# Halving the weighted expert products by PSUM bank, with their own semaphores and new issue orders, in a fused spiking-mixer and expert kernel

## The chip, the cores and the metric

One core of a Trainium2 chip runs the whole program. The metric is the device time of one execution in microseconds. The kernel before was timed three times and profiled once; the profile is one more execution of the same program.

## What is computed

The input x is 4 sequences of 2048 tokens with 256 channels. Two sandwiched sublayers are added to it:

```
x = x + layernorm(attn(layernorm(x)))     # attn: time mix, then channel mix, each followed by LIF spikes
x = x + layernorm(experts(layernorm(x)))

time_mix:    k, v, r = shifted mixes of x times Wk, Wv, Wr;  y = sigmoid(r) * wkv(decay, k, v) @ Wo    # a recurrence over tokens
channel_mix: sigmoid(xr @ Wr) * (square(relu(xk @ Wk)) @ Wv)                                        # hidden size 1024
experts:     t = (x @ Wm + bm) as 8 heads of 32;  w = softmax(t @ expert_emb), the 2 largest of 16 kept
             eo[e] = gelu(t @ W1[e] + b1[e]) @ W2[e] + b2[e];   out = sum over e of w[e] * eo[e], times Wo, plus bo
```

All 16 experts are computed for every head; the router's weights are zero for the experts that are not chosen. Everything is fp32 (the first expert layer in fp32r).

## The kernel before

The tokens go in 16 chunks of 128 tokens of all 4 sequences, so each chunk is 512 columns. Three chunks are under way at once: the time mix of chunk n, the channel mix, projection and routing of chunk n-1, the experts of chunk n-2, and the output of chunk n-3 (`tail`). Each engine's work is cut into labelled steps by generators (`yield "c3"`), and one hand-kept order of labels sets how the generators are interleaved. `run(order, ...)` goes through the order on every engine, and an engine does those steps that it has. `FIRST`, `FILL1` and `FILL2` fill the pipeline, `MERGED` is the body of the loop over n from 3 to 15 (13 iterations), `DRAIN1`, `DRAIN2` and `TAIL` empty it. Within an engine the order is strict: a step that waits holds all steps behind it. Across engines only semaphores order the work.

The experts take 64 turns a chunk (4 pairs of heads times 16 experts). The labels that matter here:

- `l0`..`l63` (TensorE, L1141): the first layer of a turn, two matmuls into one of two PSUM tiles `hp`. `l` of turn i waits for the Gelu of turn i-2.
- `e0`..`e63` (ScalarE, L581): Gelu of `hp` into a slot of `g`, 128x1024.
- `y0`/`y0_`..`y15`/`y15_` (TensorE, L1161): the second layer of a unit of 4 turns. `rp` is one PSUM tile of two banks; `y3` fills bank 0 with 4 matmuls, `y3_` fills bank 1 (8 records each in the trace, since an fp32 matmul is two passes). The trace has 16 rows for a whole unit and 8 for a half.
- `c0`..`c15` (VectorE, L984): the weighted product of a unit, `cw = (rp + b2) * wbs`, both banks in one instruction of 128x1024. It waits for `l2_ps`, which the last matmul of `y3_` raises, and for the weights `wbs`, which SyncE broadcasts from DRAM into one of two buffers (`w0`..`w15`, four DMAs each). `y4` waits for `c3` (semaphore `c_ok`) because it overwrites `rp`; `w5` waits for `c3` because it overwrites its buffer.
- `q0`, `q1` (TensorE, L1126): the sum of 8 units of `cw` into bank 0 or 1 of `rp`; `cb0`, `cb1` (ScalarE) copy it out. `y8` waits for `cb0`.

The steps of the mixes that the new orders move:

- `r`, `r_` (TensorE, L1050 with `wr`): the two halves of the receptance product, into the PSUM tile `mp`; `re` (ScalarE, L531): Tanh of it. `ex` and `ex2` (ScalarE, L525, L526, L535): exponentials of the recurrence. Gelu and Exp lie in different table sets, so a change between them costs an `ACT_TABLE_LOAD`.
- `o`, `dl`, `pq`, `nm`, `y` (VectorE, L813 to L851): the recurrence. `pq` needs the exponentials of `ex`, `nm` those of `ex2`. `y` holds the reciprocal of 128x1024.
- `gt`, `li2`, `ap3`, `ap4`, `fl2` (VectorE, L891 to L913): gate, spikes and normalisation of the channel mix. `gt` needs all of `kv`..`kv3` (TensorE, L1090). `fl2` needs `ft2` (TensorE, L1096), a transpose of one column. `t4` (TensorE, L1037) turns the normalised tokens, `yt` (ScalarE) copies them, `pj`, `pj_` (TensorE, L1050 with `wm`) project them, `th` (ScalarE) and `tl0`, `tl1` (VectorE, L922) split the result, `lg`, `rb`, `rc`, `rd` (VectorE, L935 to L969) route, `wT` (TensorE, L1118) turns the weights.
- `sp0`, `sp1` (SyncE, L323): 16 DMAs each that bring the projected tokens to `ts`. `fl`, `d2`, `mx2` (VectorE): end of the time mix, after `ft` (TensorE).

Of the kernel before, what the change touches and what calls it, by code (L numbers as in the profile page):

```python
# [38 lines left out]
MERGED = """l0 e0 l1 e1 w0 q1 l2 cb1 l3 e2 r2 r2_ e3 l4 e4 l5 xl out e5 rr w1 z l6 l7 n5 e6 f0 st0 f0_ g0 e7 l8 xb y0 y0_ fz  # L39
sm0 e8 f1 l9 s0 c0 e9 ap0 l10 f1_ l11 y1 y1_ g1 e10 f2 e11 c1 l12 l13 f2_ e12 e13 l14 g2 w2 l15 e14 y2 e15 w3  # L40
y2_ t1 at st c2 d1 l16 mxk l17 ct y3 y3_ f3 e16 e17 l18 l19 c3 e18 f3_ e19 s1 g3 l20 w4 l21 y4 w5 mxv y4_ k s2
e20 l22 e21 l23 k_ e22 mxr e23 l24 c4 l25 ke e24 y5 y5_ e25 kv w6 l26 l27 e26 kv1 l28 e27 l29 kv2 e28 s3 e29 l30
l31 kv3 e30 o c5 l32 dl y6 e31 y6_ gt v e32 l33 l34 w7 c6 e33 v_ e34 l35 li2 xf ap3 ve l36 ap4 y7 e35 ex y7_ r
ft2 l37 c7 w8 q0 e36 l38 fl2 e37 l39 r_ cb0 pq e38 y8 e39 y8_ re w9 ex2 l40 e40 c8 y9 y9_ nm l41 c9 l42 e41 e42
l43 e43 w10 l44 l45 e44 y10 e45 l46 y10_ l47 e46 l48 e47 t4 y c10 l49 e48 sm1 yt w11 l50 xs e49 pj e50 l51 pj_
l52 e51 th l53 tl0 y11 y11_ e52 e53 tl1 c11 lg l54 y12 y12_ l55 e54 l56 ra e55 w12 u rb u_ e56 l57 e57 l58 c12
y13 rc l59 e58 y13_ l60 e59 w13 l61 c13 e60 y14 e61 l62 l63 e62 sp0 w14 rd li y14_ c14 e63 wT y15 wc w15 y15_
c15 ft ws fl d2 mx2 sp1""".split()
# [5 lines left out]
FILL2 = """w0 l0 e0 l1 e1 r2 l2 e2 l3 r2_ e3 l4 l5 e4 y0 w1 y0_ e5 rr l6 e6 l7 f0 l8 c0 e7 l9 e8 f0_ e9 l10 g0 l11 e10 w2
y1 y1_ f1 l12 e11 l13 f1_ c1 e12 e13 y2 y2_ l14 l15 g1 e14 e15 f2 xl l16 l17 f2_ e16 l18 e17 st0 sm0 c2 l19 y3
g2 e18 y3_ e19 ap0 t1 w3 l20 s0 at c3 l21 d1 e20 e21 w4 ct mxk y4 y4_ l22 l23 w5 e22 f3 c4 e23 f3_ l24 l25 g3
e24 y5 y5_ mxv k s1 e25 l26 l27 c5 e26 k_ e27 l28 s2 y6 ke w6 y6_ kv l29 e28 e29 kv1 mxr l30 s3 l31 kv2 e30 kv3
c6 xf e31 o dl gt l32 l33 e32 e33 y7 v l34 w7 e34 l35 v_ li2 l36 ap3 ap4 e35 ve y7_ ft2 c7 ex r l37 e36 q0 l38
fl2 e37 pq l39 cb0 r_ y8 w8 e38 e39 y8_ re w9 t4 c8 xs l40 ex2 e40 y9 l41 sm1 y9_ e41 l42 l43 e42 e43 nm l44 l45
e44 e45 l46 yt w10 c9 y y10 l47 y10_ e46 l48 pj e47 l49 c10 e48 l50 e49 l51 e50 w11 pj_ l52 y11 w12 th y11_ tl0  # L60
tl1 e51 c11 e52 lg l53 e53 l54 y12 y12_ ra w13 u rb l55 e54 u_ l56 c12 rc e55 l57 y13 e56 l58 e57 e58 l59 y13_
e59 l60 sp0 c13 l61 e60 w14 y14 l62 e61 e62 li l63 rd e63 y14_ wT c14 y15 w15 wc ws y15_ sp1 c15 ft fl d2 mx2""".split()
DRAIN1 = """l0 l1 e0 e1 q1 cb1 l2 l3 e2 out l4 e3 l5 r2 e4 w0 l6 e5 e6 r2_ l7 l8 z y0 y0_ rr e7 f0 w1 c0 l9 e8 f0_ e9 l10
l11 g0 y1 y1_ c1 e10 l12 e11 f1 l13 e12 l14 e13 f1_ e14 l15 w2 l16 y2 g1 y2_ w3 f2 e15 e16 s0 n5 l17 l18 e17 c2
e18 f2_ l19 l20 g2 y3 y3_ c3 e19 f3 e20 xb l21 s1 e21 l22 f3_ e22 l23 y4 w4 g3 y4_ e23 kv l24 e24 c4 l25 w5 e25
y5 y5_ l26 s2 c5 w6 e26 l27 kv1 e27 fz l28 st l29 y6 e28 y6_ e29 l30 e30 l31 e31 kv2 l32 s3 l33 e32 c6 kv3 w7 gt
xf l34 e33 e34 l35 y7 e35 y7_ l36 l37 e36 c7 li2 w8 q0 ft2 e37 l38 ap3 ap4 l39 w9 cb0 y8 e38 y8_ fl2 l40 e39 l41
c8 t4 e40 l42 y9 y9_ e41 c9 l43 e42 yt l44 xs pj e43 pj_ e44 th tl0 l45 l46 e45 y10 y10_ e46 l47 w10 c10 tl1 l48
lg e47 w11 l49 e48 l50 e49 l51 y11 y11_ e50 e51 sp0 w12 c11 ra l52 l53 rb e52 y12 y12_ l54 e53 e54 l55 l56 w13
e55 l57 e56 c12 e57 y13 l58 l59 y13_ e58 e59 l60 rc e60 l61 w14 c13 y14 e61 l62 rd l63 e62 y14_ wT c14 e63 w15  # L70
y15 y15_ wc c15 ws sp1""".split()
DRAIN2 = """l0 l1 q1 e0 e1 cb1 l2 w0 e2 l3 w1 out l4 z e3 l5 xb e4 y0 l6 n5 e5 l7 e6 e7 y0_ c0 l8 w2 l9 y1 e8 l10 e9 e10 l11
y1_ l12 e11 c1 l13 e12 e13 y2 l14 e14 l15 y2_ w3 e15 c2 l16 l17 e16 w4 fz st e17 y3 l18 e18 l19 y3_ c3 w5 e19
l20 l21 y4 e20 e21 l22 l23 y4_ e22 c4 e23 l24 e24 l25 y5 e25 l26 l27 y5_ e26 e27 l28 l29 e28 e29 c5 y6 l30 w6
l31 e30 y6_ e31 c6 l32 l33 e32 y7 l34 e33 w7 y7_ c7 e34 l35 e35 l36 e36 q0 l37 l38 w8 cb0 e37 y8 l39 w9 y8_ c8
e38 e39 l40 l41 e40 e41 y9 l42 e42 l43 w10 y9_ c9 e43 l44 l45 y10 e44 l46 e45 l47 e46 y10_ e47 c10 l48 l49 e48
y11 e49 l50 e50 l51 e51 y11_ w11 l52 c11 l53 y12 e52 e53 w12 l54 l55 w13 e54 y12_ c12 e55 l56 e56 l57 e57 y13
# [1143 lines left out]
```

## Time and profile before

| | before |
|---|---|
| median of 3 runs | 2293.56 us (2291.15 to 2296.54) |
| the profiled execution, own time | 2291.39 us |
| its span from the first to the last instruction | 2289.6 us |
| mean granted TensorE clock | 0.982 |
| TensorE matmul busy | 2099.3 us (92%) |
| ScalarE busy | 1515.1 us (66%) |
| VectorE busy | 1448.3 us (63%) |

The busy times are unions of the instructions' spans in one execution. Matmuls are pipelined, so a busy TensorE is not one that works at its peak; where its pace matters, the starts of matmuls are compared. The execution's own time is 1.8 us above its span.

### The profile page before, as it was taken

The numbers are of one execution on the slowest core, as the hardware profiler recorded it, in microseconds if no ns is written. First come the engines' busy times: TensorE is split into PE (matmuls) and PEld (weight loads), VectorE is DVE, ScalarE is ACT, GpSimd is POOL, SyncE is SP. The second block draws the span as 40 slices with busy tenths as digits, with TensorE's granted clock in tenths as the row PEclk, the third lists the DMA queues.
The fourth block names the chain that finished last, engine by engine and source line by source line (L and its number), as shares of the span: only waits on it lengthen the run. The fifth ranks groups of instructions, "written<-read, shape, count | busy, mean of one in ns | idle before, by whom it ended". The sixth has DMA issues, their size and how long they took to land. (4 is left out here: it accounts for less than half of the span.)

```text
span 2289.6 us, 31300 instructions
## 1 busy us (share of the span) xinstructions
PE 2099.3 (92%) x9824; PEld 938.9 (41%) x9824; DVE 1448.3 (63%) x1956; ACT 1515.1 (66%) x1546; POOL 213.2 (9%) x333
## 2 busy tenths in 40 slices
...
GB/s 104 10 37 97 65 125 83 112 95 84 132 72 117 82 109 107 76 130 65 133 83 104 112 74 126 69 135 75 94 120 64 142 64 126 81 99 108 120 134 83
DMA packets 119698, 220.26 MB, mean 96 GB/s; under 512 B 34496, under 2 KB 64064, under 8 KB 119616
## 3 DMA queue, kind: packets, MB, share of 16 engines
...
## 5 line engine op out<-in xcount | busy, mean ns | idle before, releaser
L581 ACT ACTIVATE g<-hp,b1t 128x1024 f32<-128x1024 f32 x1024 | 1089.8, 1112 | 491.0 <-PE hp L1141 412.1
L1141 PE MATMUL hp<-ts,w1s 128*128 128x512 f32 x2048 | 738.5, 471 | 26.4 <-ACT g L581 22.9
L1161 PE MATMUL rp<-g,w 128*32 128x512 f32 x4096 | 509.0, 604 | 47.1 <-DVE cw L984 46.2
L984 DVE SCALAR_TENSOR_TENSOR cw<-rp,b2t,wbs 128x1024 f32<-128x1024 f32 x256 | 328.1, 1282 | 324.4 <-PE rp L1161 241.0
L1141 PEld LDWEIGHTS hp<-ts,w1s 128*128 128x128 f32 x2048 | 358.7, 190 | 403.1 <-issue 190.8
L1050 PE MATMUL mp<-s,fwk 128*128 128x512 f32 x512 | 244.1, 605 | 5.9 <-ACT AT L502 2.4
L1090 PE MATMUL mp<-c,fwv 128*128 128x512 f32 x512 | 231.1, 595 | 1.2 <-ACT s L518 1.2
L1161 PEld LDWEIGHTS rp<-g,w 128*32 128x32 f32 x4096 | 102.1, 109 | 287.5 <-issue 224.1
L1050 PEld LDWEIGHTS mp<-s,fwk 128*128 128x128 f32 x512 | 93.7, 191 | 121.3 <-issue 98.1
L1090 PEld LDWEIGHTS mp<-c,fwv 128*128 128x128 f32 x512 | 95.8, 190 | 112.0 <-issue 108.2
L891 DVE COPY c<-last_v 128x8 f32<-128x8 f32 x16 | 2.8, 175 | 200.4 <-PE mp L1090 200.4
L1126 PE MATMUL rp<-cw,stack 128*32 128x512 f32 x1024 | 117.9, 602 | 5.2 <-DVE cw L984 5.2
L554 ACT ACTIVATE c<-mp 128x1024 f32<-128x1024 f32 x64 | 65.6, 1025 | 75.7 <-PE mp L1050 75.3
L842 DVE RECIPROCAL s<-s 128x1024 f32<-128x1024 f32 x16 | 104.7, 6544 | 0.0
L425 POOL TENSOR_TENSOR tiny_f<-mv_f,eps 128x4 f32<-128x4 f32 x16 | 3.2, 198 | 1037.9 <-DVE mv_f L661 1037.9
L450 POOL TENSOR_TENSOR tiny_c<-rs,one 128x4 f32<-128x4 f32 x16 | 10.1, 634 | 891.9 <-DVE last_v L913 891.9
L1050 PE MATMUL mp<-s,wo 128*128 128x512 f32 x128 | 62.2, 630 | 33.0 <-DVE last_y L851 22.2
L991 DVE TENSOR_TENSOR comb<-rp,bo_b 128x1024 f32<-128x1024 f32 x16 | 19.6, 1225 | 113.2 <-PE rp L1176 113.2
L884 DVE TENSOR_TENSOR c<-c 128x1024 f32<-128x1024 f32 x64 | 78.0, 1220 | 11.5 <-ACT c L554 10.9
L1050 PE MATMUL mp<-s,fwr 128*128 128x512 f32 x128 | 63.6, 640 | 10.1 <-DVE s L876 10.0
L1050 PE MATMUL mp<-s,wk 128*128 128x512 f32 x128 | 63.7, 625 | 4.8 <-DVE s L806 3.6
L806 DVE SCALAR_TENSOR_TENSOR s<-s,vecs,AT 128x512 f32<-128x512 f32 x96 | 67.5, 747 | 0.5
...
## 6 DMA issues: line engine op xcount, KB each, us to landing
wbs<-wd SPq DMA_DIRECT2D x1024, 128.0 KB, 2.6
ts<-c SPq DMA_DIRECT2D x512, 64.0 KB, 2.0
...
```

Source lines behind the costliest of these rows:

```text
L554: sc.activation(kk[r], mp[:, :, :], ACT.Relu).then_inc(s["relu"], 1)
L581: sc.activation(g[:, i % GS], hp[i % 2][:, :, :], ACT.Gelu, bias=b1t[:, e:e + 1]).then_inc(s["g_ok"], 1)
L806: q.did(ve.scalar_tensor_tensor(blk(dst, k), blk(D, k), vec(m, k), before(blk(AT, k)), ALU.mult, ALU.add))
L842: q.did(ve.reciprocal(DEN, DEN))
L884: ve.tensor_tensor(kk[r], kk[r], kk[r], ALU.mult).then_inc(s["sq"], 1)
L984: ve.scalar_tensor_tensor(cw[:, u % CW], rp[:, :, :], b2t[:, gg:gg + 1], wbs[:, i], ALU.add, ALU.mult).then_inc(s["c_ok"], 1)
L991: ve.tensor_tensor(z, otok, bo_b[:, :].rearrange("p (o c) -> p o c", o=1).to_broadcast([P, B, C]), ALU.add).then_inc(s["fin"], 1)
L1050: t = te.matmul(mp[:, m, :], w[:, k, c:c + P], rhs[:, k, :], start=k == 0, stop=k == nk - 1)
L1090: t = te.matmul(mp[:, h, :], fwv[:, k, h * P:(h + 1) * P], kk[r][:, k % 2, :], start=k == 0, stop=k == FB - 1)
L1126: t = te.matmul(rp[HD * r:HD * r + HD, c, :], stack[:, :], cw[:, (r // 2) * NG + gg, r % 2, :], start=gg == 0, stop=gg == NG - 1)
L1141: t = te.matmul(hp[i % 2][:, h, :], w1s[:, e, :], ts[:, 2 * q + h, :], start=True, stop=True)
L1161: t = te.matmul(rp[HD * j:HD * j + HD, i, :], w2[:, EG * gg + j, :], g[:, (EG * u + j) % GS, i, :], start=True, stop=True)
```

## The change

The weighted product becomes two instructions of 128x512, one for each bank of `rp` (`c3` and the new label `c3_`). `l2_ps0` and `c_ok0` are new semaphores for the first half. `y4` waits for the first half of the product of unit 3 alone, `y4_` for the second half; a product's first half waits for the first half of its unit.

```diff
                 for u in range(UNITS):
                     yield f"c{u}"
-                    dve.wait_ge(s["l2_ps"], m * UNITS + u + 1)
+                    dve.wait_ge(s["l2_ps0"], m * UNITS + u + 1)
...
-                    ve.scalar_tensor_tensor(cw[:, u % CW], rp[:, :, :], b2t[:, gg:gg + 1], wbs[:, i],
+                    ve.scalar_tensor_tensor(cw[:, u % CW, 0], rp[:, 0, :], b2t[:, gg:gg + 1], wbs[:, i, 0],
+                                            ALU.add, ALU.mult).then_inc(s["c_ok0"], 1)
+                    yield f"c{u}_"
+                    dve.wait_ge(s["l2_ps"], m * UNITS + u + 1)
+                    ve.scalar_tensor_tensor(cw[:, u % CW, 1], rp[:, 1, :], b2t[:, gg:gg + 1], wbs[:, i, 1],
                                             ALU.add, ALU.mult).then_inc(s["c_ok"], 1)
...
             def combine(m, c):
 
+                pe.wait_ge(s["c_ok0"], m * UNITS + CW * c + CW)
                 pe.wait_ge(s["c_ok"], m * UNITS + CW * c + CW)
...
                             else:
-                                pe.wait_ge(s["c_ok"], m * UNITS + u)
+                                pe.wait_ge(s["c_ok0"], m * UNITS + u)
                             if u == CW:
                                 pe.wait_ge(s["cm_ok"], m * 2 + 1)
                         else:
                             yield f"y{u}_"
+                            if u:
+                                pe.wait_ge(s["c_ok"], m * UNITS + u)
                         for j in range(EG):
                             t = te.matmul(rp[HD * j:HD * j + HD, i, :], w2[:, EG * gg + j, :],
                                           g[:, (EG * u + j) % GS, i, :], start=True, stop=True)
-                    t.then_inc(s["l2_ps"], 1)
+                        t.then_inc(s["l2_ps" if i else "l2_ps0"], 1)
```

The orders `FILL1`, `FILL2`, `MERGED`, `DRAIN1` and `DRAIN2` are written anew. `FIRST` and `TAIL` stay. The line of the loop's order around `q0`, before and after:

```diff
-ft2 l37 c7 w8 q0 e36 l38 fl2 e37 l39 r_ cb0 pq e38 y8 e39 y8_ re w9 ex2 l40 e40 c8 y9 y9_ nm l41 c9 l42 e41 e42
+e35 ap3 ap4 y7_ ex w8 c7 c7_ ft2 fl2 r r_ re q0 l36 ex2 l37 cb0 y8 pq y8_ e36 l38 c8 e37 l39 t4 e38 l40 e39 y9
```

What that makes of the three engines in the loop's second half follows. On ScalarE, behind the Gelu `e35`, before (`A2` and `s2` are written by `ex`, `s7` by `re`, `s4` by `ex2`, `comb` by `cb0`, `g` by the Gelus):

```order
L525 ACT_TABLE_LOAD
L525 ACTIVATE A2<-s1 128x8x128
L526 ACTIVATE s2<-s1 128x1024
...
L581 ACT_TABLE_LOAD
L581 ACTIVATE g<-hp0,b1t 128x1024
...
L581 ACTIVATE g<-hp1,b1t 128x1024
...
L588 COPY comb<-rp 128x512
...
L581 ACTIVATE g<-hp0,b1t 128x1024
...
L531 ACTIVATE s7<-mp 128x1024
L535 ACT_TABLE_LOAD
L535 ACTIVATE s4<-s1,uw 128x512 x2
...
L581 ACT_TABLE_LOAD
```

and after:

```order
L527 ACT_TABLE_LOAD
L527 ACTIVATE A2<-s1 128x8x128
L528 ACTIVATE s2<-s1 128x1024
L533 ACTIVATE s7<-mp 128x1024
L537 ACTIVATE s4<-s1,uw 128x512 x2
...
L590 COPY comb<-rp 128x512
...
L583 ACT_TABLE_LOAD
L583 ACTIVATE g<-hp0,b1t 128x1024
```

The Gelus `e36` to `e39`, which stood between `ex` and `re`, stand behind `cb0`, and `ex`, `re`, `ex2` and `cb0` follow each other with one table load ahead of them and one behind, where there were four. (All other lines are two further down in the changed file.)

On VectorE, from the gate `gt` (L891, L892) to `fl2` (L771), before:

```order
L891 COPY c3<-last_v2 128x8
L892 SCALAR_TENSOR_TENSOR c3<-c1,mp 128x8x128
L984 SCALAR_TENSOR_TENSOR cw<-rp,b2t,wbs 128x1024
L897 SCALAR_TENSOR_TENSOR c2<-half,c3 128x1032
L899 TENSOR_REDUCE mx2<-c2 128x1
L904 TENSOR_SCALAR c5<-c6,tiny_c 128x256 x4
L908 TENSOR_SCALAR c4<-c6,tiny_c 128x256 x4
L984 SCALAR_TENSOR_TENSOR cw<-rp,b2t,wbs 128x1024
L771 TENSOR_REDUCE fm<-mp 1x1
```

and after:

```order
L893 COPY c3<-last_v2 128x8
L894 SCALAR_TENSOR_TENSOR c3<-c1,mp 128x8x128
L899 SCALAR_TENSOR_TENSOR c2<-half,c3 128x1032
L901 TENSOR_REDUCE mx2<-c2 128x1
L986 SCALAR_TENSOR_TENSOR cw<-rp,b2t,wbs 128x512
L990 SCALAR_TENSOR_TENSOR cw<-rp,b2t,wbs 128x512
L906 TENSOR_SCALAR c5<-c6,tiny_c 128x256 x4
L910 TENSOR_SCALAR c4<-c6,tiny_c 128x256 x4
L986 SCALAR_TENSOR_TENSOR cw<-rp,b2t,wbs 128x512
L990 SCALAR_TENSOR_TENSOR cw<-rp,b2t,wbs 128x512
L773 TENSOR_REDUCE fm<-mp 1x1
```

`li2` (the scan and the maximum) went ahead of the product of unit 6, which is now two rows; the product of unit 7, two rows as well, stays ahead of `fl2`.

On TensorE, from `y7` to `y9`, before (`s4,wr` is a half of `r`, `cw,stack` is `q0`, `ident,mx2` is `ft2`, `hp0` and `hp1` are turns `l`, `g,w2` are units `y`):

```order
L1161 MATMUL rp<-g,w2 32x512 x8
...
L1050 MATMUL mp<-s4,wr 128x512 x2
...
L1096 MATMUL mp<-ident,mx2 1x128
...
L1141 MATMUL hp1<-ts,w1s 128x512 x2
...
L1126 MATMUL rp<-cw,stack 32x512 x16
...
L1141 MATMUL hp0<-ts,w1s 128x512 x2
...
L1141 MATMUL hp1<-ts,w1s 128x512 x2
...
L1050 MATMUL mp<-s4,wr 128x512 x2
...
L1161 MATMUL rp<-g,w2 32x512 x8
...
L1141 MATMUL hp0<-ts,w1s 128x512 x2
...
L1161 MATMUL rp<-g,w2 32x512 x8
```

and after, behind `y7` (`ident,c4` is `t4`):

```order
L1102 MATMUL mp<-ident,mx2 1x128
...
L1056 MATMUL mp<-s4,wr 128x512 x2
...
L1056 MATMUL mp<-s4,wr 128x512 x2
...
L1133 MATMUL rp<-cw,stack 32x512 x16
...
L1148 MATMUL hp0<-ts,w1s 128x512 x2
...
L1148 MATMUL hp1<-ts,w1s 128x512 x2
...
L1170 MATMUL rp<-g,w2 32x512 x8
...
L1148 MATMUL hp0<-ts,w1s 128x512 x2
...
L1148 MATMUL hp1<-ts,w1s 128x512 x2
...
L1043 MATMUL mp<-ident,c4 128x128 x8
...
L1148 MATMUL hp0<-ts,w1s 128x512 x2
...
L1170 MATMUL rp<-g,w2 32x512 x8
```

`l36` and `l37` moved behind `q0`, both halves of `r` stand ahead of `q0`, `ft2` ahead of `r`, and `l38`, `l39` and `t4` between `y8` and `y9`. Behind `y9` (not shown) the first half of `pj` stands after `l42` and the second after `l49`, where `l42` to `l45` followed each other and `pj` began after `l50`; `y11` comes after `l51` in place of `l53`, and `y12` is parted from `y12_` by `l54`, the first half of `u` and `l55`. `y15` follows `wT` as before, and `q1` the `l1` of the next iteration. On SyncE the loop's order is unchanged but for the output store.

## Rows read from the trace of the kernel before

**Rows 1.** Waits of TensorE, whole span: us in total, times, longest.

```profile
PE rp L1161 <- DVE cw L984: 46.2, 46, 3.4
PE hp L1141 <- ACT g L581: 22.9, 74, 0.7
```

**Rows 2.** Timeline of TensorE, `out` of loop iterations 1 and 13: start, us, [idle before].

```profile
323.50 0.38 PE L1176 MATMUL rp<-fo,comb 128*128 128x256 f32 x1
...
1942.02 0.38 PE L1176 MATMUL rp<-fo,comb 128*128 128x256 f32 x1
```

**Rows 3.** Timeline of TensorE, loop iteration 7, from `y7` to `q1`.

```profile
1200.47 1.92 PE L1161 MATMUL rp<-g,w 128*32 128x512 f32 x16
...
1204.82 3.64 PE L1126 MATMUL rp<-cw,stack 128*32 128x512 f32 x32
...
1214.68 1.92 PE L1161 MATMUL rp<-g,w 128*32 128x512 f32 x16 [0.86 <-DVE cw L984]
...
1221.31 1.07 PE L1161 MATMUL rp<-g,w 128*32 128x512 f32 x8
1222.30 0.74 PE L1141 MATMUL hp<-ts,w1s 128*128 128x512 f32 x2
...
1225.00 1.04 PE L1037 MATMUL mp<-ident,c 128*128 128x128 f32 x8
...
1232.90 1.92 PE L1161 MATMUL rp<-g,w 128*32 128x512 f32 x16
...
1249.76 1.22 PE L1141 MATMUL hp<-ts,w1s 128*128 128x512 f32 x4
...
1254.28 1.92 PE L1161 MATMUL rp<-g,w 128*32 128x512 f32 x16 [1.59 <-DVE cw L984]
...
1257.61 3.64 PE L1126 MATMUL rp<-cw,stack 128*32 128x512 f32 x32 [0.28 <-DVE cw L984]
```

**Rows 4.** Timeline of ScalarE, loop iteration 7: `ex`, `cb0`, `re`, Gelus.

```profile
1203.96 1.04 ACT L526 ACTIVATE s<-s 128x1024 f32<-128x1024 f32 x1
...
1208.60 0.59 ACT L588 COPY comb<-rp 128x512 f32<-128x512 f32 x1 [0.17 <-PE rp L1126]
...
1211.33 1.02 ACT L531 ACTIVATE s<-mp 128x1024 f32<-128x1024 f32 x1
...
1216.46 6.15 ACT L581 ACTIVATE g<-hp,b1t 128x1024 f32<-128x1024 f32 x6
```

**Rows 5.** Timeline of VectorE, loop iteration 7, from `c6` to `c14`.

```profile
1195.18 1.28 DVE L984 SCALAR_TENSOR_TENSOR cw<-rp,b2t,wbs 128x1024 f32<-128x1024 f32 x1 [0.94 <-PE rp L1161]
...
1202.46 1.28 DVE L984 SCALAR_TENSOR_TENSOR cw<-rp,b2t,wbs 128x1024 f32<-128x1024 f32 x1
...
1204.46 0.28 DVE L771 TENSOR_REDUCE fm<-mp 1x1 f32<-1x128 f32 x1 [0.71 <-PE mp L1096]
...
1206.45 0.69 DVE L826 TENSOR_SCALAR A<-A 128x1024 f32<-128x1024 f32 x1
...
1215.03 1.23 DVE L836 SCALAR_TENSOR_TENSOR s<-s 128x1024 f32<-128x1024 f32 x1 [0.40 <-ACT s L535]
...
1231.43 1.28 DVE L984 SCALAR_TENSOR_TENSOR cw<-rp,b2t,wbs 128x1024 f32<-128x1024 f32 x1
...
1234.89 1.28 DVE L984 SCALAR_TENSOR_TENSOR cw<-rp,b2t,wbs 128x1024 f32<-128x1024 f32 x1 [0.32 <-PE rp L1161]
...
1252.94 1.28 DVE L984 SCALAR_TENSOR_TENSOR cw<-rp,b2t,wbs 128x1024 f32<-128x1024 f32 x1 [1.03 <-DMA wbs<-wd]
```

**Rows 6.** Timeline of SyncE, loop iteration 7: `sp0`.

```profile
1238.34 10.04 SPq L323 DMA_DIRECT2D ts<-c  x16
```

**Rows 7.** Groups by line and shape: busy us, mean ns | idle before.

```profile
L984 DVE SCALAR_TENSOR_TENSOR cw<-rp,b2t,wbs 128x1024 f32<-128x1024 f32 x256 | 328.1, 1282 | 324.4 <-PE rp L1161 241.0 <-issue 38.4 <-DMA wbs<-wd 26.9
...
L581 ACT ACT_TABLE_LOAD x44 | 56.5, 1283 | 2.7 <-ACT s L535 2.2
...
L922 DVE SCALAR_TENSOR_TENSOR c<-mp,bmt,c 128x512 fp32r<-128x512 f32 x32 | 23.8, 750 | 8.4 <-ACT c L565 8.3
```

More of the change, by code:

```diff
@@ L36 @@
 TAIL = "xb q1 cb1 out z n5 fz st".split()
[L39 to L42, printed above, removed]
```

74 lines of the change are left out of this document (40 added, 34 removed).

## The prediction

> **What bounds the kernel now.** I read the busy shares in the table first: TensorE 92%, ScalarE 66%, VectorE 63%, so the time is TensorE's work and its waits. The timeline of TensorE gives the pace: the `out` matmuls of the first and the thirteenth loop iteration start at 323.50 and 1942.02 [rows 2], 134.9 us for each of 12 periods, so the 13 iterations hold about 1750 of the 2289.6 us. What is won there counts 13 times.
>
> The waits of TensorE come next. The longest in total is for the weighted product (`cw`), 46.2 us in 46 waits, then for the Gelus, 22.9 us in 74 [rows 1]. I went to one steady iteration to see where they lie. From `y0` to `y7` none of note stands; they are in the second half: `y9` idles 0.86 us for `c8`, `y15` 1.59 us for `c14`, and `q1` 0.28 us for `c15` [rows 3]. The idle time counts from the modelled end of the matmul before, so it gives a delay only to a few tenths.
>
> Why the products come late is in VectorE's rows. In the second half VectorE runs nearly without a break: `fl2` at 1204.46, `pq` at 1206.45, and from there the recurrence, with `c8`, `c9` between its parts, until `c10` at 1231.43 [rows 5]. `y11` at 1232.90 [rows 3] starts as soon as `c10` is over. `c11` ends at 1236.17, and `c14` starts at 1252.94 after 1.03 us of waiting for its weights [rows 5], which SyncE issues behind the 16 DMAs of `sp0`, 10.04 us [rows 6]. So there are three arms to `y15`: TensorE's own work, VectorE's queue, and SyncE's.
>
> **The price of a half.** The whole product takes 1282 ns for 1024 elements; the same operation from PSUM on 512 elements (`tl0`, `tl1`) takes 750 [rows 7]. I take 0.75 us a half, since operation, source and size agree, so a unit costs VectorE 0.22 us more (256 units: 56 us on an engine with 37% to spare). The bounds are 0.64 (half of 1282, no fixed part) and 1.28 (no gain from the smaller size).
>
> The Trainium skill, "VectorE: DVE Perf Modes", in its section on the TRN2 errata, speaks against such a split: each instruction pays a fixed part, 120 cycles from PSUM, so many small ones pay it many times. By its formula a half would be an estimated 0.66 us and the split 0.12 us dearer than the whole. The rows say 0.22, so the trace agrees with the rule and puts a larger number on it. By the figure of the Trainium skill the sum would be some 0.2 us an iteration better, 2252.
>
> **`c7` to `y11` (VectorE).** `li2` now runs ahead of `c6`, where VectorE idled 0.94 us [rows 5]; `kv3` comes one `l` earlier. An `l` costs 0.48 us: two of them span 1.22, one 0.74 [rows 3]. With the second half of `c6` (0.22) `c7` starts at 1202.46 - 0.94 - 0.48 + 0.22 = 1201.3, its halves end at 1202.8, and `ft2`, now straight behind `y7_`, is done by then. `fl2` to `pq` took 1.99 [rows 5], so `pq` could start at 1204.75; the Exp that it needs ends at 1205.0 [rows 4]. Take 1205.0, 1.45 earlier. From `pq` to `c10` it was 24.98, in which `nm` waited 0.40 for `ex2` [rows 5]; `ex2` comes earlier, `c8` and `c9` add 0.44: 25.0. `c10` starts at 1230.0, its first half ends at 1230.8, and `y11` can start.
>
> **`y7` to `y11` (TensorE, ScalarE).** `l36` goes behind `y7`, which starts at 1200.0. `y7` to `q0` took 4.35 [rows 3] with one half of `r` and `l37`; now both halves of `r` (what is left for one is 1.9) and no `l`: `q0` at 1205.8. `re` and `ex2` together take about 2.6 (1211.33 to 1216.46 less two table loads of 1.28 [rows 4, 7]), so they are over before `q0`. `cb0` started 3.78 after `q0` and takes 0.59 [rows 3, 4]: it ends at 1210.1. One table load and `e36` to `e39` at 1.03 each (6.15 for six [rows 4]) end at 1215.5, so `y9` starts at 1215.6. That is 0.9 later than before, but `t4` (1.04 [rows 3]) lies behind it. Here two loads (2.57 us of ScalarE) are saved and most of it is given back: ScalarE waits for `r_`, then for `q0`, with no Gelu to fill.
>
> From `y9` to `y11` it was 18.22. Two `l` (0.96) and `t4` leave this stretch, and the `l` that waited for Gelus (22.9 over 13 iterations [rows 1], 1.76 each) are now parted by the halves of `pj`; I take 1.2 of that away. `y11` at 1230.6 by TensorE, so VectorE's 1230.8 decides. Before, with the two `l` not yet done, it would have been 1231.9: 1.1 won.
>
> **`y11` to `q1`.** TensorE: 21.38 before [rows 3], less the idle 1.59, plus two `l` (0.96), plus one more parted unit, `y12` (at most 0.5: two halves span 2.14 against 1.92, and an `l` between halves 0.26 more than a following one [rows 3]): 21.25, `y15` at 1252.1. SyncE: both halves of `c10`, `tl0`, both of `c11` end at 1233.8; 16.77 later, as before (1236.17 to 1252.94), comes `c14`, at 1250.5, and its first half releases `y15` at 1251.3. VectorE: those 16.77 less the wait 1.03, plus `tl1` (0.75) and two second halves (0.44), give 1250.7 and 1251.5. So TensorE decides, `y15` starts 2.2 earlier, and `c14`'s second half is done before `y15_`. `c15`'s first half runs under `y15_`, so `q1`'s 0.28 goes too. Together 2.5 us an iteration.
>
> **The rest.** In the first half the products have 5 us and more before their next reader, so split halves cost nothing there; if that cover went, it would be 0.22 a unit. SyncE's queue keeps its order except that the output store now stands ahead of `w7`; the store waits for VectorE work that is placed ahead of `c5`, and `w7` waits for `c5_` anyhow. `FILL2` has the same second half: 2.5. `DRAIN1` and `DRAIN2` have no recurrence; each ends in the same wait for `c14` and `c15`, 1.87 less about 0.4 that stays: 3 for both. `FILL1` I put at nothing.
>
> **Sum.** 13 x 2.5 + 2.5 + 3 = 38. The profiled execution took 2291.39 with a span of 2289.6; it becomes 2253.4. The median of the runs shown is 2.2 above it: 2255, 1.7% faster. Two kernels under 0.2% (4.6 us) apart can't be told apart here.
>
> **Rivals.**
> *The Gelu waits stay.* If `pj` between the `l` does not feed ScalarE, `y11` is set by TensorE at 1231.8, 0.1 won, and `y15` 1.2, with `q1` 1.5 an iteration: 2270, and up to 2280 if the gap behind `q0` grows by another 0.7. For it: ScalarE has one Gelu in 10 us there. Against: all of them then follow without a gap. Chance 0.20.
> *The halves do nothing.* `c14` waits for a DMA, not for `y14`. If `c11_` ends no earlier, `c14` stays at 1252.94, the half wins 0.5, and any new wait of that size cancels it: 2285 to 2295. Against it: `c11_` hangs on `pq`, whose start is 1.45 earlier by two separate moves. Chance 0.08.
> *Slower: the half costs nearly as much as the whole.* At 1.28 us `pq` moves by 0.8, four halves add 2.1, `c10` 0.5, so `y11` is at 1234.2; `c10_` and the halves of `c11` add 1.6, `c14` comes at 1255.6 and `y15` at 1256.9, 2.6 later than before: 13 x 2.3 = 30 slower, 2323. Between 0.75 and 1.28 the gain passes zero at about 1.03 us a half; above it the kernel is slower. For it: the 750 is of an operation that writes fp32r, the product's fixed part is not shown. Against: both read one bank of PSUM and one SBUF tile, and 2 x 750 lies close above 1282. With it I count any other slowing. Chance 0.10.
> *More goes.* If VectorE's arm is shorter and TensorE's waits for Gelus all vanish, 4 us an iteration: 2235. Chance 0.06.
> *The forecast*, 2241 to 2268 as its own range: 0.56.
>
> The range for 8 in 10 is 2240 to 2285: it leaves out the last-named rival, the slower one and a part of the second. Faster 0.83, the same 0.07, slower 0.10.
>
> **What would show it.** Period near 132.3 between `out` matmuls. VectorE's product rows at 128x512, 512 of them, near 750 ns. ScalarE's table loads down by 2 an iteration. `pq` 5.0 us after `y7`'s start (6.0 before), no wait ahead of `nm`. The wait of `y15` for `cw` gone, and a wait at `y11` for `c10` in its place. The prediction fails if a half takes over 1 us, if `r_` waits for `fl2` and pushes `re` and `q0`, or if TensorE waits at `y9` for Gelus by more than a microsecond beyond the 0.9.

## The result and the profile after

The changed kernel takes 2235.51 us (median of 4 runs, 2234.25 to 2236.5) against 2292.36 us for the kernel before in the same comparison (2290.66 to 2296.54): a ratio of 0.9749, 95% interval 0.9732 to 0.9766, 2.5% faster. The forecast was 2255, with 2240 as the low end. The direction was right; the gain is half as large again, 57 us for 38, and the time lies 4.5 us below the range. The profiled execution took 2235.18 us with a span of 2233.4.

The table of stretches shows where it came from. First the kernel before, then the changed one: the fill up to the second one, the second fill, the loop, the first drain, and the rest, each cut at the first TensorE instruction of the stage; the columns are length, then busy time with the number of instructions of TensorE, its weight loads, VectorE, ScalarE and GpSimd, then TensorE's granted clock, the share of time that the DMA engines were busy, and GB/s.

```profile
0.00:176.17 176.17, 84.47 (x191) 36.80 (x192) 112.33 (x156) 30.14 (x40) 27.89 (x77) 0.85 0.20 49
176.17:311.79 135.62, 126.38 (x569) 55.90 (x567) 84.98 (x107) 96.10 (x98) 11.13 (x16) 0.96 0.34 96
311.79:2065.46 1753.67, 1684.42 (x7982) 759.26 (x7983) 1165.52 (x1569) 1238.34 (x1261) 170.54 (x234) 1.00 0.35 99
2065.46:2183.37 117.91, 113.72 (x578) 51.86 (x574) 54.22 (x79) 80.89 (x80) 1.20 (x2) 1.00 0.39 109
2183.37:2289.60 106.23, 90.34 (x516) 35.09 (x512) 31.22 (x45) 69.67 (x67) 2.41 (x4) 0.96 0.37 109
```

```profile
0.00:174.31 174.31, 86.04 (x192) 38.23 (x192) 112.33 (x156) 30.16 (x40) 27.94 (x77) 0.84 0.21 49
174.31:306.32 132.01, 125.49 (x569) 55.16 (x567) 87.39 (x123) 93.97 (x96) 5.49 (x16) 0.97 0.36 97
306.32:2014.63 1708.31, 1677.19 (x7983) 754.78 (x7983) 1198.72 (x1777) 1206.05 (x1235) 172.66 (x234) 1.00 0.35 102
2014.63:2130.56 115.93, 114.00 (x579) 51.19 (x575) 57.49 (x95) 80.82 (x80) 1.21 (x2) 1.00 0.39 113
2130.56:2233.40 102.84, 89.50 (x516) 33.90 (x512) 34.11 (x62) 69.59 (x67) 2.42 (x4) 0.97 0.38 114
```

The differences, against the terms of the forecast: start and first fill 1.9 (forecast 0), second fill 3.6 (2.5), loop 45.4 (13 x 2.5 = 32.5), drains with the tail 2.0 + 3.4 = 5.4 (3). They sum to 56.2, the difference of the spans. The loop is where the forecast fell most short.

The waits of TensorE, which answer to [rows 1]: in total us, times, longest.

```profile
PE hp L1148 <- ACT g L583: 29.3, 61, 0.7
...
PE rp L1170 <- DVE cw L986: 2.7, 3, 2.3
```

The waits for the product went from 46.2 us to 2.7; those for Gelus grew from 22.9 to 29.3. The groups by line and shape, which answer to [rows 7]: a half takes 748 ns (forecast 750), two of them 1496 for the 1282 of the whole, and ScalarE's loads of the Gelu table fell from 44 to 30 (all its table loads from 88 to 60, two an iteration).

```profile
L986 DVE SCALAR_TENSOR_TENSOR cw<-rp,b2t,wbs 128x512 f32<-128x512 f32 x256 | 191.6, 748 | 226.7 <-PE rp L1170 204.5 <-issue 8.2 <-DVE mv_a L663 4.7
L990 DVE SCALAR_TENSOR_TENSOR cw<-rp,b2t,wbs 128x512 f32<-128x512 f32 x256 | 191.6, 748 | 41.2 <-PE rp L1170 29.1
...
L583 ACT ACT_TABLE_LOAD x30 | 38.5, 1283 | 0.7
```

One steady iteration on TensorE, against [rows 3] (`y7`, `q0`, an `l` that waits, `y9`, two `l` that wait, `y11`, `y15`, `q1`; the other rows are left out):

```profile
1172.40 1.92 PE L1170 MATMUL rp<-g,w 128*32 128x512 f32 x16
...
1177.89 3.64 PE L1133 MATMUL rp<-cw,stack 128*32 128x512 f32 x32
...
1187.85 1.92 PE L1170 MATMUL rp<-g,w 128*32 128x512 f32 x16
...
1194.28 0.74 PE L1148 MATMUL hp<-ts,w1s 128*128 128x512 f32 x2 [0.74 <-ACT g L583]
...
1199.55 0.73 PE L1148 MATMUL hp<-ts,w1s 128*128 128x512 f32 x2 [0.74 <-ACT g L583]
...
1202.86 1.92 PE L1170 MATMUL rp<-g,w 128*32 128x512 f32 x16
...
1224.16 1.92 PE L1170 MATMUL rp<-g,w 128*32 128x512 f32 x16
...
1227.15 3.64 PE L1133 MATMUL rp<-cw,stack 128*32 128x512 f32 x32
```

`y9`, `y15` and `q1` no longer wait; what waits most is `l45` and `l49`, for Gelus. VectorE in the same iteration, against [rows 5] (`c7` in two halves, `pq`, both halves of `c9`, both of `c10`, and of `c14`):

```profile
1173.54 0.75 DVE L986 SCALAR_TENSOR_TENSOR cw<-rp,b2t,wbs 128x512 f32<-128x512 f32 x1
1174.40 0.75 DVE L990 SCALAR_TENSOR_TENSOR cw<-rp,b2t,wbs 128x512 f32<-128x512 f32 x1
...
1177.04 0.69 DVE L828 TENSOR_SCALAR A<-A 128x1024 f32<-128x1024 f32 x1
...
1189.05 0.75 DVE L986 SCALAR_TENSOR_TENSOR cw<-rp,b2t,wbs 128x512 f32<-128x512 f32 x1 [0.17 <-DVE s L841]
1189.84 0.75 DVE L990 SCALAR_TENSOR_TENSOR cw<-rp,b2t,wbs 128x512 f32<-128x512 f32 x1
...
1202.05 0.75 DVE L986 SCALAR_TENSOR_TENSOR cw<-rp,b2t,wbs 128x512 f32<-128x512 f32 x1
1202.72 0.74 DVE L990 SCALAR_TENSOR_TENSOR cw<-rp,b2t,wbs 128x512 f32<-128x512 f32 x1
...
1222.85 0.75 DVE L986 SCALAR_TENSOR_TENSOR cw<-rp,b2t,wbs 128x512 f32<-128x512 f32 x1
```

`c7` starts 1.14 us after `y7`, while `y7_` still runs (it started 1.99 after it before); `c10`'s first half ends at 1202.80 and `y11` starts at 1202.86; `c14` has no wait for its weights any more, and `y15` starts 0.56 after its first half is done.

ScalarE's timeline around `cb0`, against [rows 4]: ScalarE waits 1.28 us for `q0` and loads the Gelu table only then.

```profile
1181.68 0.59 ACT L590 COPY comb<-rp 128x512 f32<-128x512 f32 x1 [1.28 <-PE rp L1133]
1182.29 1.28 ACT L583 ACT_TABLE_LOAD   x1
1183.59 4.13 ACT L583 ACTIVATE g<-hp,b1t 128x1024 f32<-128x1024 f32 x4
```

The steady iteration (the median of those without the two disturbances that follow) fell from 134.0 to 131.04 us, 2.96, and 13 of them give 38.5. Of the other 6.9 us of the loop about 6 are four stretches before the change in which TensorE's granted clock was 0.5 (1.2 GHz) for 3.41 us. They lie in three iterations, of 137.35, 135.37 and 135.65 us; half of each stretch, some 1.7 us of work, is lost by estimate. The loop of the changed kernel has none. Half a microsecond more lies in two longer iterations that both kernels have (last section). This is the second of the four: the windows around it (columns as above), then VectorE's `c14` and TensorE's `y15` behind it.

```profile
442.00:445.77 3.77, 1.57 (x16) 0.56 (x12) 1.99 (x3) 2.04 (x3) 0.00 (x0) 1.00 0.96 246
445.77:449.18 3.41, 3.41 (x18) 0.52 (x13) 0.00 (x0) 0.00 (x0) 0.00 (x0) 0.50 0.51 137
```

```profile
444.29 1.28 DVE L984 SCALAR_TENSOR_TENSOR cw<-rp,b2t,wbs 128x1024 f32<-128x1024 f32 x1 [1.58 <-DMA wbs<-wd]
```

```profile
445.63 3.56 PE L1161 MATMUL rp<-g,w 128*32 128x512 f32 x16 [2.14 <-DVE cw L984]
```

`c14` waited 1.58 us for its weights, more than the 1.03 of [rows 5], `y15` waited 2.14 for it, not 1.59, and then took 3.56 us for the usual 1.92.

### The profile page after: what moved, and what is told of

Its sections match the earlier page's. It is cut to its first block and busy times, and to the rows that moved or that the text cites. A ratio compares the mean times of both kernels' runs of the same rounds, so it can differ in the third digit from the quotient of the medians.

```text
span 2233.4 us, 31573 instructions
## 1 busy us (share of the span) xinstructions
PE 2092.2 (94%) x9824; PEld 933.3 (42%) x9824; DVE 1490.0 (67%) x2212; ACT 1480.6 (66%) x1518; POOL 209.7 (9%) x333
## 5 line engine op out<-in xcount | busy, mean ns | idle before, releaser
L1148 PE MATMUL hp<-ts,w1s 128*128 128x512 f32 x2048 | 746.8, 473 | 32.4 <-ACT g L583 29.3
L986 DVE SCALAR_TENSOR_TENSOR cw<-rp,b2t,wbs 128x512 f32<-128x512 f32 x256 | 191.6, 748 | 226.7 <-PE rp L1170 204.5
L990 DVE SCALAR_TENSOR_TENSOR cw<-rp,b2t,wbs 128x512 f32<-128x512 f32 x256 | 191.6, 748 | 41.2 <-PE rp L1170 29.1
```

Source lines behind the costliest of these rows:

```text
L986: ve.scalar_tensor_tensor(cw[:, u % CW, 0], rp[:, 0, :], b2t[:, gg:gg + 1], wbs[:, i, 0], ALU.add, ALU.mult).then_inc(s["c_ok0"], 1)
L990: ve.scalar_tensor_tensor(cw[:, u % CW, 1], rp[:, 1, :], b2t[:, gg:gg + 1], wbs[:, i, 1], ALU.add, ALU.mult).then_inc(s["c_ok"], 1)
L1148: t = te.matmul(hp[i % 2][:, h, :], w1s[:, e, :], ts[:, 2 * q + h, :], start=True, stop=True)
```

## The experiments

Medians of the distances between the starts of `l0`, `y7`, `y9`, `y11`, `y15` and the next `l0`, in us, worked out from the TensorE timeline of each profile (`y7` to `y9` of the changed kernel above: 1187.85 - 1172.40 = 15.45); the iteration over the loop's first twelve, the stretches over its first eleven. The 134.20 before is lifted by the iterations in which the clock fell; a steady one takes 134.0. The fourth last column counts the stretches of granted clock 0.5 in the loop of the one profiled execution. The kernel before was timed again beside each group of runs, and its median lay between 2292.4 and 2296.8 us, once at 2299.2 (the runs with the Gelu load early, with `c10` inside `y`, and with both). So the ratios and the iterations compare better than the last column.

| kernel | iteration | l0-y7 | y7-y9 | y9-y11 | y11-y15 | clock 0.5 | 2nd fill | drain 1 | median us |
|---|---|---|---|---|---|---|---|---|---|
| before | 134.20 | 78.33 | 14.19 | 18.23 | 21.47 | 4 | 135.62 | 117.91 | 2292.4 |
| changed | 131.04 | 77.39 | 15.45 | 15.01 | 21.32 | 0 | 132.01 | 115.93 | 2235.5 |
| halves only | 133.03 | 77.86 | 13.66 | 18.78 | 20.67 | 2 | 134.00 | 116.06 | 2266.9 |
| orders only | 133.56 | 77.86 | 15.44 | 16.14 | 22.23 | 1 | 135.52 | 122.61 | 2280.6 |
| loads back | 133.20 | 77.38 | 17.60 | 15.01 | 21.32 | 5 | 131.98 | 115.93 | 2268.1 |
| li2 back | 131.28 | 77.39 | 15.44 | 15.25 | 21.32 | 1 | 132.01 | 115.95 | 2240.6 |
| late start | 132.79 | 77.99 | 15.51 | 15.74 | 21.68 | 2 | 134.04 | 120.15 | 2269.0 |
| late release | 132.02 | 77.39 | 15.45 | 15.67 | 21.63 | 2 | 133.82 | 119.47 | 2255.7 |
| c14 later by three | 132.88 | 77.54 | 15.45 | 15.01 | 23.01 | 0 | 135.07 | 116.52 | 2259.6 |
| c14 later by four | 134.31 | 77.44 | 15.45 | 15.01 | 23.80 | 5 | 136.23 | 117.38 | 2281.6 |
| Gelu load early | 130.83 | 77.45 | 15.06 | 15.12 | 21.33 | 1 | 132.05 | 116.04 | 2236.0 |
| c10 inside y | 131.03 | 77.39 | 15.44 | 14.99 | 21.31 | 1 | 131.94 | 115.94 | 2238.5 |
| both of these | 130.75 | 77.46 | 15.06 | 15.01 | 21.33 | 0 | 131.97 | 116.03 | 2230.9 |
| units parted | 131.16 | 77.46 | 14.86 | 14.83 | 22.13 | 0 | 132.02 | 116.02 | 2236.9 |

**Halves alone.** The code of the changed kernel, the orders of before with a second half behind each first, at `c7` for instance:

```diff
-ft2 l37 c7 w8 q0 e36 l38 fl2 e37 l39 r_ cb0 pq
+ft2 l37 c7 c7_ w8 q0 e36 l38 fl2 e37 l39 r_ cb0 pq
```

> The code of the changed kernel (halves, a semaphore each) with the orders of before, the second half of each product right behind the first. Theory A (two arms: the orders shorten the VectorE and ScalarE way to y11 and with it to c14; a half only takes 0.53 us, 1.28 less 0.75, off each release, and costs VectorE 0.22 a unit): the wait at y9 shrinks by 0.5 and the one at q1 by 0.3, but c8, c9, c10 and c11 put 0.2 each into VectorE's run to c14, so most of the wait at y15 (1.6) stays, and with it stretches of granted clock 0.5 behind it in some iterations: 2278 to 2292 us. Rival B (the halves are the gain, the orders only make room for them): the waits for the weighted product go to under 10 us in total and the time to 2262 or below.

Measured 2266.92 us, ratio 0.9879 (0.9863 to 0.9896): between A and B. The waits for the product fell to 21.1 us. `y9` comes 0.53 earlier after `y7`, as A had it, and `y9` to `y11` gives that back (18.23 to 18.78; the first `l` that waits there for a Gelu waits 0.92 and not 0.37); `y11` to `y15` wins 0.80, where A had next to nothing. The first drain (116.06) is as short as in the changed kernel: there the halves do all of it, and the new order without them costs 4.7 us (122.61).

**Orders alone.** The code of before with the orders of the changed kernel, a whole product in the place of each second half:

```diff
-ap3 ap4 y7_ ex w8 c7 c7_ ft2 fl2 r r_ re q0
+ap3 ap4 y7_ ex w8 c7 ft2 fl2 r r_ re q0
```

> The code of before (whole products, one semaphore each) with the orders of the changed kernel, the whole product where the second half stands there. Theory A: VectorE passes pq at the same time or up to 0.2 us earlier, c8 and c9 cost 0.4 less, c10 is whole 0.5 later than its first half is in the changed kernel, so y11 comes 0.1 later; y15 had 0.56 us to spare and stays without a wait; q1 waits about 0.3. That is 0.4 an iteration, some 6 us in all: 2238 to 2248 us, and no stretch of granted clock 0.5 in the loop. Rival B (the halves are the gain): the waits at y11 and y15 for a whole product come back at 1 us and more, 2262 to 2280.

Measured 2280.63 us, ratio 0.9933 (0.9917 to 0.9950): A fell, clearly, and B's range was missed by 0.6 us. `y9` to `y11` wins 2.1 us, but `y11` waits for a whole `c10`, and `y15` and `q1` for whole products again. The one stretch of clock 0.5 here lasted 10.24 us, where A had said there would be none; its iteration took 140.27 us. The rows of VectorE and TensorE in one iteration (`c7` and `pq`; `y7`, `y11`, `y15`) show what A had left out:

```profile
1197.42 1.28 DVE L985 SCALAR_TENSOR_TENSOR cw<-rp,b2t,wbs 128x1024 f32<-128x1024 f32 x1 [0.95 <-PE rp L1162]
...
1200.60 0.69 DVE L827 TENSOR_SCALAR A<-A 128x1024 f32<-128x1024 f32 x1
```

```profile
1195.43 1.92 PE L1162 MATMUL rp<-g,w 128*32 128x512 f32 x16
...
1227.01 1.49 PE L1162 MATMUL rp<-g,w 128*32 128x512 f32 x12 [1.08 <-DVE cw L985]
...
1249.25 1.92 PE L1162 MATMUL rp<-g,w 128*32 128x512 f32 x16 [0.89 <-DVE cw L985]
```

The whole `c7` starts 1.99 us after `y7`, since it waits for both banks; the half starts at 1.14. So a half wins twice, at its start and at its release, and A had counted the release alone. By the table halves alone win 1.17 us an iteration, orders alone 0.64, both 3.16: 1.35 us belong to neither, only to both together. Counted from steady iterations alone it is 1.1, 0.4 and 2.96, with 1.4 for both together.

**The two wins of a half apart.** In the changed kernel, one semaphore each:

```diff
-                    dve.wait_ge(s["l2_ps0"], m * UNITS + u + 1)
+                    dve.wait_ge(s["l2_ps"], m * UNITS + u + 1)
```

> The changed kernel, but the first half of each product waits until the second half of its unit is done too (the semaphore of the whole unit); the release of the next unit by halves stays. Theory J (a half wins twice: VectorE starts while TensorE still computes the other bank, 0.86 us a unit, and releases the next unit 0.65 earlier, and both lie on the way to y11): c7 starts 0.86 later, pq 0.4 to 0.5, c9 0.86, y11 0.8 to 0.9, and q1 0.3 more: 1.0 to 1.3 an iteration and 3 in the drains, 2248 to 2256. Rival K (only the early release counts): 2234 to 2239.

```diff
-                                pe.wait_ge(s["c_ok0"], m * UNITS + u)
+                                pe.wait_ge(s["c_ok"], m * UNITS + u)
```

> The changed kernel, but the first half of each unit waits until both halves of the product before it are done; the early start of the products stays. Theory J: y11 waits for c10's second half, 0.65 later; y15 has 0.5 to spare behind that; the drains lose 2 to 4: 0.6 to 0.8 an iteration, 2245 to 2251. Rival L (only the early start counts): 2234 to 2239. By theory J the two losses together come near to what the orders without the halves lacked against the changed kernel, 2.5 us a steady iteration.

Measured 2269.02 us (ratio 0.9899, 0.9882 to 0.9915) and 2255.66 us (0.9839, 0.9823 to 0.9856). J holds in kind: both count, K and L fall. Both cost more than J said, and both times lie above its ranges. The late start costs 1.75 us an iteration (`y11` 0.73, `y15` 0.36, `q1` 0.57) and 4.2 in the first drain; the late release 0.98 (0.66 at `y11`, 0.31 at `y15`, where J had seen room) and 3.5 in that drain. Together they make 2.73, near the 2.52 that the orders alone lack. TensorE's waits in the run with the late start:

```profile
PE rp L1170 <- DVE cw L986: 19.6, 33, 2.8
PE rp L1133 <- DVE cw L990: 9.0, 16, 1.6
```

**Table loads back.** Two Gelus stand between the Exps and the Tanh again:

```diff
-ft2 fl2 r r_ re q0 l36 ex2 l37 cb0 y8 pq y8_ e36 l38 c8 e37 l39 t4 e38 l40 e39 y9
+ft2 fl2 r l36 q0 e36 l37 cb0 e37 r_ re ex2 y8 pq y8_ l38 c8 e38 l39 t4 l40 e39 y9
```

> The changed kernel, with only the stretch from y7 to y9 of the loop's order put back to a mixed order on TensorE and ScalarE: two Gelus stand between the Exps and the Tanh again, so ScalarE loads its tables twice more an iteration (2.57 us). Theory A: Tanh and the last Exps come 3 to 5 us later, nm on VectorE waits for them by 1 to 2 us, c10 and y11 come later by that, y15 keeps what it has to spare: 0.8 to 1.5 us an iteration, 2246 to 2256. Rival C (the loads lie beside other work; what counts is only that Gelus and units follow each other): within 2 us of the changed kernel, 2233 to 2238.

Measured 2268.14 us, ratio 0.9875 (0.9859 to 0.9892). C falls, and A has the sign but not the place: `y7` to `y9` gets 2.15 us longer, while `y9` to `y11` keeps its 15.01. One `l` waits 2.4 us for its Gelu in each of the 13 iterations:

```profile
PE hp L1149 <- ACT g L584: 53.8, 48, 2.4
```

So the mixed order costs 2.15 us on the path to `y9`, where its two loads take 2.57 of ScalarE. It moves `l36`, `r_` and two Gelus as well, so the loads alone weren't measured. Five stretches of clock 0.5 begin within 2 us of the end of such a wait.

**li2 back behind c6.**

```diff
-l33 li2 e33 c6 l34 v_ l35 e34 y7 ve c6_ xf
+l33 e33 c6 l34 v_ l35 e34 y7 ve c6_ li2 xf
```

> The changed kernel with one move on VectorE undone in the loop: li2 stands behind c6 again, which had waited for y6 there. Theory A (VectorE decides y11): c6 waits 0.6 us for y6, everything from c7 to c10 comes 0.6 later, pq stands 5.2 us after y7 instead of 4.64, y11 waits 0.6 for c10, and y15 0.1 or less: 13 x 0.5 to 0.6 = 7 to 8, 2241 to 2244. Rival D (TensorE and its Gelu waits decide y11, VectorE has room): 2234 to 2237, and no wait at y11.

Measured 2240.64 us, ratio 0.9760 (0.9743 to 0.9776), 0.24 us an iteration: less than A, more than D. `pq` does come 0.51 later, but in the changed kernel `c9` has room: its first half starts 0.17 after the instruction before it and 1.20 after `y9` (as `c7` 1.14 after `y7`), and its second 0.79 after the first, where 0.66 is usual. Those 0.3 us absorb the larger part: VectorE's arm to `y11` is tied to TensorE's at `c9`.

**The granted clock.** Work for VectorE ahead of `c14`, on a spare tile; the second run has a 4 in place of each 3:

```diff
+                    for k in range(3 if u == 14 else 0):
+                        dve.wait_ge(s["spare"], m * 3 + k + 1)
+                        ve.reciprocal(spare[:, :], spare[:, :]).then_inc(s["spare"], 1)
                     dve.wait_ge(s["l2_ps0"], m * UNITS + u + 1)
```

> The changed kernel plus three reciprocals of 100 elements on a spare tile (some 2.2 us) on VectorE ahead of c14, so that y15 waits about 1.6 us for c14, as it did before the change. Theory E (an idle TensorE of this size lets its granted clock fall to 0.5 for 3.41 us in some iterations, 1.7 us of work each, as in four iterations before the change): 13 x 1.6 = 21 us from the wait and 3 to 9 from two to five such stretches, 2258 to 2266. Rival F (those stretches have another cause): 2254 to 2257, and none in the loop.

> As the run with three reciprocals ahead of c14, with a fourth: c14 comes 0.8 us later still, so y15 waits about 2.4 us, the length after which the granted clock fell in five of 13 iterations in the run with the table loads back, where 1.63 us was followed by none. Theory M (a single wait of some 1.8 us and more is enough, in some of the iterations): 0.8 an iteration, 10 us, and two to six stretches of granted clock 0.5 worth 3 to 10 us more: 2272 to 2281. Rival N (the length of this wait does not matter; what stood around it in the other kernels does): 2268 to 2271, none in the loop.

Measured 2259.61 us (ratio 0.9854, 0.9838 to 0.9870) and 2281.64 us (0.9939, 0.9922 to 0.9957). In the first `y15` idles 1.68 us in every one of 13 iterations, and no stretch of clock 0.5 follows in the loop: E falls for waits of this length, though its time fits (1.84 an iteration, 3 in the second fill). F's "none in the loop" came true and its time did not. But in the second fill of the same run `y15` idles 1.87 us, and a stretch of 3.41 us follows. In the second it idles 2.50 us in all 13, and with five of them comes such a stretch (and with the 2.67 of the second fill): M holds for the clock, at 2281.6 a little above its 2281. The iteration at 442, then its window, then the one at 712 where the clock stayed full:

```profile
442.29 3.36 PE L1175 MATMUL rp<-g,w 128*32 128x512 f32 x16 [2.50 <-DVE cw L991]
```

```profile
441.83:445.25 3.42, 2.96 (x16) 0.59 (x16) 1.82 (x3) 0.00 (x0) 0.00 (x0) 0.50 0.49 131
```

```profile
712.44 1.92 PE L1175 MATMUL rp<-g,w 128*32 128x512 f32 x16 [2.50 <-DVE cw L991]
```

The Trainium skill, "TensorE: Matmul & The Clock Gate", in its section on HAM oscillation, describes waits for data that let the clock fall so that the work behind them starts slow. The trace agrees for the waits of 2.50, in five of 13; behind those of 1.68 it shows no fall.

**What holds y11 now.** A Gelu of one column ahead of `cb0` pulls the table load into the wait for `q0`; `y` is cut in two and `c10` stands before its end; then both.

```diff
                 yield "cb0"
+                act.wait_ge(s["spare"], m)
+                sc.activation(spare[:, :], eps4[:, 0:1], ACT.Gelu).then_inc(s["spare"], 1)
```

> The changed kernel plus one Gelu of a single column into a spare tile, on ScalarE ahead of cb0, so that the table load of 1.28 us falls into the 1.28 us in which ScalarE waits for q0, and not behind cb0. Theory G (in the changed kernel two arms reach y11 at the same time, TensorE with its Gelu waits and VectorE with the recurrence; one alone wins nothing): y8 to y9 gets 0.5 to 1.0 us shorter, the wait for Gelus falls, and y11 gets a wait for c10 that takes nearly all of it back; since c9 waits 0.2 for y9 now, 0.2 an iteration may stay: 2231 to 2236 us. Rival H (the Gelu arm alone decides): 0.8 to 1.1 an iteration, 2221 to 2225.

```diff
                 q.did(ve.tensor_tensor(cols(s2), NUM, DEN, ALU.mult))
+                yield "yb"
-y e45 e46 l47 l48 e47 e48 l49 e49 c10 pj_ th xs l50 sm1 l51 y11 c10_ tl0
+y c10 c10_ yb e45 e46 l47 l48 e47 e48 l49 e49 pj_ th xs l50 sm1 l51 y11 tl0
```

> The changed kernel with both halves of c10 moved on VectorE ahead of the last four instructions of the recurrence step y (2.7 us of them), in the loop. Theory G: c10's first half ends 2.6 us earlier, but TensorE comes to y11 no earlier, for its Gelus: within 2 us of the changed kernel, 2233 to 2238. Rival I (VectorE's recurrence alone decides y11): 0.5 us and more an iteration, below 2229.

> Both of these edits together: the Gelu table load in the wait for q0, and c10 ahead of the end of the recurrence step. Theory G: now both arms to y11 are shorter, y11 comes 0.6 to 1.0 us earlier after y7; behind it c11 stands where it stood, c14 has 0.5 us to spare, so 0.5 to 0.9 an iteration: 2223 to 2229 us, faster than the changed kernel by 0.3 to 0.5%. If it stays within 2 us of the changed kernel, a third arm holds y11 or y15, and the wait of TensorE that remains names it.

Measured 2235.97 us (ratio 0.9728, 0.9709 to 0.9746), 2238.45 (0.9739, 0.9720 to 0.9758) and 2230.91 (0.9710, 0.9690 to 0.9731). Against the changed kernel the steady iteration is 0.21, 0.01 and 0.29 us shorter. The iterations of the two single edits came as G said, and H and I fall (the second run's median is 0.5 above G's range; a stretch of clock 0.5 of 6.83 us lies in its profile). G's way there did not come with the first: `y7` to `y9` is 0.39 shorter, not 0.5 to 1.0, and `y9` to `y11` gives back 0.11 of it, not nearly all. Together they win 0.29 where G had 0.5 to 0.9. The load does move, here in the run with both:

```profile
1179.19 1.28 ACT L591 ACT_TABLE_LOAD   x1
1180.48 0.20 ACT L591 ACTIVATE spare<-eps 128x1 f32<-128x1 f32 x1
1180.59 0.57 ACT L594 COPY comb<-rp 128x512 f32<-128x512 f32 x1
1181.09 2.12 ACT L585 ACTIVATE g<-hp,b1t 128x1024 f32<-128x1024 f32 x2
1183.99 3.14 ACT L585 ACTIVATE g<-hp,b1t 128x1024 f32<-128x1024 f32 x3 [0.78 <-PE hp L1153]
```

Of the 1.28 us that it saves, 0.78 goes at once into a wait for `l38`, which stands behind `y8_`; and `y9` to `y11` stays at 15.01 with `c10` out of the way: TensorE and ScalarE, which wait for each other there, are left to hold it. This version is the fastest measured; its interval just misses that of the changed kernel, which was timed in another session.

**Units parted.** To loosen that, an order of TensorE alone, on top of both:

```diff
-y8 pq y8_ e36 l38 c8 e37 l39 t4 e38 l40 e39 y9 c8_ y9_ e40 yt l41 l42 nm pj e41 l43 w9 e42 l44 e43 c9 e44 l45 c9_ w10 y10 l46 w11 y10_
+y8 pq e36 l38 y8_ c8 e37 l39 t4 e38 l40 e39 y9 c8_ l41 y9_ e40 yt l42 nm pj e41 l43 w9 e42 l44 e43 c9 y10 e44 l45 c9_ w10 y10_ l46 w11
-e45 e46 l47 l48 e47 e48 l49 e49 pj_ th xs l50 sm1 l51 y11
+e45 e46 l47 e47 pj_ l48 e48 l49 e49 th xs l50 sm1 y11 l51
```

> The run with both arms shortened, plus another order of TensorE alone between y8 and lg: an l stands between the halves of y8, of y9, of y10 and of y11, and pj_ and y10 come ahead of the l that waited longest for a Gelu. Theory G (what still holds y11 is the Gelu arm: l45 and l49 wait 1.0 us each for a Gelu, while ScalarE waits for an l in between, 2 us between y9 and y11): y9 comes 0.5 us earlier, y10 1.5, y11 as soon as c10 is ready, at 27.4 us after y7 (30.1 in the run with both), ScalarE idles under 1.2 us there; four parted units cost 0.3 each; behind y11 the routing on VectorE starts 0.5 earlier and its wait for the Exps, 1.2, goes, so c14 allows y15 1.5 to 2 us earlier: 1.2 to 2.2 us an iteration, 2202 to 2216. If it stays at 2226 or above, parted units or the wait for c14 take it back.

Measured 2236.86 us, ratio 0.9746 (0.9732 to 0.9761): a miss. `y7` to `y9` and `y9` to `y11` are 0.20 and 0.18 us shorter, not 2, though the second has an `l` (0.56) less in it, and `y11` to `y15`, where that `l` stands now between two halves, is 0.80 longer. The wait has only moved, to `y10` and to `l50`, 0.82 each, still for Gelus. How to order this stretch better is open.

## Why the prediction fell short

**The price of a half** was right: 748 ns for 750.

**c7 to y11.** Right in kind: `pq` stands 4.64 us after `y7` (forecast 5.0), `c10` 29.65 (30.0), and `y11` starts when its first half is over, at 30.46 (30.8). Of the 0.36 at `pq`, 0.25 comes from "Take 1205.0", the end of the second Exp. `pq` starts on the first, which ended 4.05 us after `y7`; VectorE's own run to `fl2` set it, as in the forecast's "could start at 1204.75", and that came 0.11 earlier. The forecast put `c7` 1.3 us after `y7`, which a whole product could not do, so its sum holds both wins of a half, in `c7` and at `y11`, without naming the first; theory A of the first two runs had forgotten it.

**y7 to y11 on TensorE.** `y9` at 15.45 for 15.6, and `y9` to `y11` at 15.01 for 15.0 (18.22 less 0.96, 1.04 and 1.2). The idle time put down to Gelus there did not shrink: 1.45 us in iteration 7 before, 1.48 in the changed kernel. But it lay in five short waits before, three of which are

```profile
1217.63 0.73 PE L1141 MATMUL hp<-ts,w1s 128*128 128x512 f32 x2 [0.37 <-ACT g L581]
1218.63 0.73 PE L1141 MATMUL hp<-ts,w1s 128*128 128x512 f32 x2 [0.27 <-ACT g L581]
1219.64 0.73 PE L1141 MATMUL hp<-ts,w1s 128*128 128x512 f32 x2 [0.27 <-ACT g L581]
```

and lies in two long ones now. By its start each `l` in that chain came 1.00 us after the one before, 0.52 over the 0.48 of an `l`, where 0.27 counts as idle. So the rival "The Gelu waits stay" is true of the idle time and false of the time: TensorE reaches `y11` at the same moment as `c10`, and no wait for `c10` shows there. "Most of it is given back", of the two table loads, held: ScalarE idles 0.60 us for `r_` and 1.28 for `q0`, together 1.88 of 2.57.

**y11 to q1.** 21.30 for 21.25, and `q1` 0.35 earlier for 0.28; `out` behind it 0.13 more, not foreseen.

**The sum**, "13 x 2.5 + 2.5 + 3 = 38", failed in its sizes, and these are the failing terms. The loop's 2.5 is 2.96 in a steady iteration, 6.0 us in all: 0.36 of it at `pq`, the rest in tenths. The loop also lost 6.9 us in which its four stretches of granted clock 0.5 are nearly all, and for which the sum had no term: it took every iteration as a steady one. The second fill won 3.6 for 2.5; the halves alone give 1.6 of it and the orders alone 0.1, so again it takes both. The drains won 5.4 for 3: the two stages took 117.91 and 88.51 us before (the second up to `q1`), 115.93 and 85.13 after, and 116.06 and 85.12 with halves alone. TensorE waited 2.01 and 3.81 us for products in these two stages before, and waits 0.16 and 0.97 now; the forecast had 1.87 in each, of which 0.4 stays. "`FILL1` I put at nothing": its stage went from 97.40 to 96.07 us; with the old order in the run of halves alone it took 97.18, with the new one in that of orders alone 95.87, so its order did that; the other 0.5 lies ahead of TensorE's first instruction, which starts at 22.52 us before and 22.03 after, and at 21.6 to 22.7 over these kernels. That makes 6.0 + 6.9 + 1.1 + 2.4 + 1.9 = 18.3, the 56.2 less the 38 within 0.1.

**The rivals.** "The halves do nothing" falls with the two runs that part halves and orders, "slower" with the 748 ns. "More goes" gave the time almost to the microsecond, 2235, by another road: an iteration won 3.0 and not 4, and the Gelu waits did not vanish. The clock, the fills and the drains made up the rest, so that its time fits by luck.
